# A decoder layer on one core: attention outputs stored feature-first, the softmax division moved into the cross stage

## What was changed

In the attention stage the step `o_t` is gone. ScalarE copies the undivided output of four heads, with the sums in it, into one of two buffers, and each is stored as it lies, features on partitions, 256 KB for four heads (32 rows for each head, of which 17 are used). In the cross stage a DMA loads all sums (4 x 32 heads on 128 partitions, 512 tokens), VectorE inverts them once, and they are split into two fp32r parts. `o_t` is now two fp32r matmuls with a 0/1 matrix that spread a head's inverted sum over its 16 feature rows (features are loaded in the order element first, then head, and the rows of the output weights are permuted to match). VectorE multiplies the loaded outputs with that (`div_done`), ScalarE makes `t_hi`, VectorE `t_lo`. `energies(0)` moves ahead of `o_t(0)` in the plan. Some semaphores are shared, and the first `c_lo` is ahead of GpSimd's constants.

```diff
@@ attention plan
-            at += [(t + 4 * g + 5.6, "pv", r, g), (t + 4 * g + 7.75, "o_t", r, g)]
+            at += [(t + 4 * g + 5.6, "pv", r, g), (t + 4 * g + 8.5, "o_out", r, g)]
@@ attention, sync
-                if kind == "o_t" and step[2] == GROUPS - 1:
-                    sp.wait_ge(norm_done, GROUPS * (r + 1))
-                    sp.dma_start(o_dram[r // PER_BATCH, :, (r % PER_BATCH) * FR:(r % PER_BATCH + 1) * FR].rearrange("(i p) f -> p i f", p=P),
-                                 o_n[:, r % 2]).then_inc(o_stored[r % 2], 16)
+                if kind == "o_out":
+                    g = GROUPS * r + step[2]
+                    sp.wait_ge(o_copied, g + 1)
+                    h = (HR * r + 4 * step[2]) % HEADS
+                    sp.dma_start(o_dram[r // PER_BATCH, h:h + 4].rearrange("h d t -> (h d) t"), o_sb[:, g % 2]).then_inc(o_stored[g % 2], 16)
@@ attention, scalar
-                    if g >= 1:
-                        wait_full(act, ("o_t", (g - 1) // GROUPS, (g - 1) % GROUPS))
-                    act.activation(o_sb[:], ps_o[:], ACT.Copy).then_inc(o_copied, 1)
+                    if g >= 2:
+                        act.wait_ge(o_stored[g % 2], 16 * (g // 2))
+                    act.activation(o_sb[:, g % 2], ps_o[:], ACT.Copy).then_inc(o_copied, 1)
@@ attention, vector
-                if kind == "o_t":
-                    ...
-                    dve.reciprocal(r_den[:, g % 2], heads[:, :, :, DK]).then_inc(den_done, 1)
-                    ...
-                    for i in range(TILES):
-                        last = dve.tensor_tensor(
-                            o_n[:, r % 2, i, step[2] * 64:(step[2] + 1) * 64].rearrange("p (h d) -> p h d", h=4),
-                            heads[:, i, :, 0:DK], r_den[:, g % 2, i].unsqueeze(2).broadcast_to([P, 4, DK]), ALU.mult)
-                    ...
@@ attention, tensor
-                if kind == "o_t":
-                    ...
-                    for i in range(TILES):
-                        mm = pe.transpose(ps[:, i * P:(i + 1) * P], o_sb[:, i * P:(i + 1) * P], c.id_f[:])
-                    mm.then_inc(full, 1)
@@ cross plan
-    plan = turned("o_t", 0) + energies(0) + rows("o_proj", 0) + turned("a_t", 0) + energies(1)
+    plan = energies(0) + turned("o_t", 0) + rows("o_proj", 0) + turned("a_t", 0) + energies(1)
@@ cross, sync
-            sp.dma_start(on_sb[:, 0], o_dram[0].rearrange("(i p) f -> p i f", p=P)).then_inc(on_in[0], 16)
+            def load_o(b):
+                for k in range(KC):
+                    heads = o_dram[b, k * HEADS // KC:(k + 1) * HEADS // KC]
+                    sp.dma_start(on_sb[:, b % 2, k], heads[:, 0:DK].rearrange("h d t -> d h t")).then_inc(on_in[b % 2], 16)
+
+            sp.dma_start(den[:], o_dram[:, :, DK].rearrange("b h t -> (b h) t")).then_inc(den_in, 16)
...
+            load_o(0)
             sp.dma_start(x_sb[:, 1], wo_t.rearrange("(k p) n -> p k n", p=P)).then_inc(wo_in, 16)
             sp.dma_start(x_sb[:, 0], x[0].rearrange("(i p) f -> p i f", p=P)).then_inc(x_in[0], 16)
-            sp.dma_start(on_sb[:, 1], o_dram[1].rearrange("(i p) f -> p i f", p=P)).then_inc(on_in[1], 16)
...
+                if step == ("energy", 0, TILES - 1):
+                    load_o(1)
@@ cross, scalar
+            act.activation(id_r[:], c.id_f[:].rearrange("p (g h) -> p g h", g=B * KC).unsqueeze(2)
+                           .broadcast_to([P, B * KC, DK, HEADS // KC]), ACT.Copy).then_inc(w_hi_done, 1)
...
+            weights(den[:], den_hi[:], den_inv, 1)
...
-                    act.wait_ge(full[bank], nth + 1)
+                    if kind == "o_t":
+                        act.wait_ge(div_done, KC * b + k + 1)
+                    else:
+                        act.wait_ge(full[bank], nth + 1)
...
+                    src = on_sb[:, b % 2, k] if kind == "o_t" else ps[bank][:]
+                    act.activation(t_hi[:, n % 2, k], src, ACT.Copy).then_inc(t_hi_done, 1)
@@ cross, vector
+            dve.wait_ge(den_in, 16)
+            dve.reciprocal(den[:], den[:]).then_inc(den_inv, 1)
+            dve.wait_ge(w_hi_done, 3)
+            low(den[:], den_hi[:], den_lo[:])
...
+                if kind == "o_t":
+                    n, k = turn_no[step[:2]], step[2]
+                    dve.wait_ge(full[bank], nth + 1)
+                    dve.wait_ge(on_in[b % 2], 16 * KC * (b // 2 + 1))
+                    dve.tensor_tensor(on_sb[:, b % 2, k], on_sb[:, b % 2, k], ps[bank][:], ALU.mult).then_inc(div_done, 1)
+                    for m in ((k - 1,) if 0 < k < KC - 1 else (k - 1, k) if k else ()):
+                        dve.wait_ge(t_hi_done, KC * n + m + 1)
+                        dve.tensor_tensor(t_lo[:, n % 2, m], on_sb[:, b % 2, m], t_hi[:, n % 2, m].bitcast(F32), ALU.subtract).then_inc(t_lo_done, 1)
@@ cross, tensor
+                if kind == "o_t":
+                    spread = id_r[:, KC * b + step[2]].rearrange("p d h -> p (d h)")
+                    pe.wait_ge(w_lo_done, 2)
+                    for m, part in enumerate((den_hi, den_lo)):
+                        mm = pe.matmul(out[:], spread, part[:], start=m == 0, stop=m == 1)
```

More of the change, by code:

```diff
@@ L37 @@
 ROWS_S = D // PIECES
+CONSTS = 15
 NEG = -1e30
@@ L128, in attention @@
     plan, times = attention_plan()
-    general = [s for s in plan if s[0] in ("proj_q", "proj_k", "proj_v", "max_t", "o_t", "entry_w", "entry_v", "entry_s")]
+    general = [s for s in plan if s[0] in ("proj_q", "proj_k", "proj_v", "max_t", "entry_w", "entry_v", "entry_s")]
     bank_of = {s: (n % 2, n // 2) for n, s in enumerate(general)}
     s_order = {s: n for n, s in enumerate(s for s in plan if s[0] == "score_max")}
-    vector_plan = later(plan, times, ("proj_q", "proj_k", "o_t", "entry_v", "entry_s", "split_x"), ("proj_v", "max_t", "entry_w"), 0.4)
+    vector_plan = later(plan, times, ("proj_q", "proj_k", "entry_v", "entry_s", "split_x"), ("proj_v", "max_t", "entry_w"), 0.4)
     p_order = {s: n for n, s in enumerate(s for s in plan if s[0] in ("proj_q", "proj_k"))}
@@ L154, in attention @@
         rest = sb("rest", [P, T], F32)
-        o_sb = sb("o_sb", [P, T], F32)
-        o_n = sb("o_n", [P, 2, TILES, FR], F32)
-        r_den = sb("r_den", [P, 2, TILES, 4], F32)
+        o_sb = sb("o_sb", [P, 2, T], F32)
         n_max = sb("n_max", [P, 2, HR, TILES], F32)
@@ L192, in attention @@
         x_loaded, x_hi_done = sem("x_loaded"), sem("x_hi_done")
-        x_lo_done, x_lo_pool = sem("x_lo_done"), sem("x_lo_pool")
-        const_done, ones_done, fill_done, o_cleared = sem("const_done"), sem("ones_done"), sem("fill_done"), sem("o_cleared")
+        x_lo_done = sem("x_lo_done")
+        const_done, ones_done, o_cleared = sem("const_done"), sem("ones_done"), sem("o_cleared")
         g_full = [sem(f"g_full{i}") for i in range(2)]
@@ L203, in attention @@
         m_step, e_full, exp_done = sem("m_step"), sem("e_full"), sem("exp_done")
-        pv_done, o_copied, den_done, norm_done = (
-            sem("pv_done"), sem("o_copied"), sem("den_done"), sem("norm_done"))
+        pv_done, o_copied = sem("pv_done"), sem("o_copied")
         o_stored = [sem(f"o_stored{i}") for i in range(2)]
@@ L259, in _ @@
                     sp.dma_start(x_raw[:], x_t[0].rearrange("(k p) t -> p k t", p=P)).then_inc(x_loaded, 16)
-            sp.wait_ge(fill_done, 5)
+            sp.wait_ge(const_done, 5)
             sp.dma_start(k_st[ROWS:MROWS].rearrange("o s h t -> o (s h t)").rearrange("o (n t) -> o n t", t=P),
@@ L273, in _ @@
                     sp.wait_ge(x_lo_done, r)
-                    sp.wait_ge(x_lo_pool, 1)
+                    sp.wait_ge(const_done, CONSTS + 1)
                     for i in range(2):
@@ L306, in _ @@
         def _(pool):
[L307 to L312, removed]
+            pool.memset(c.id_f[:], 0.0).then_inc(const_done, 1)
+            pool.memset(mask[:], 0.0).then_inc(const_done, 1)
+            pool.memset(after[:], 1.0).then_inc(const_done, 1)
+            pool.memset(mask_e[:], 0.0).then_inc(const_done, 1)
+            pool.memset(ones_b[:], 1.0).then_inc(const_done, 1)
+            pool.wait_ge(const_done, 5)
             pool.affine_select(out=c.id_f[:], in_=c.id_f[:], compare_op=ALU.not_equal, fill=1.0, base=0,
@@ L327, in _ @@
                                pattern=[[-1, P]], channel_multiplier=1).then_inc(const_done, 1)
-            pool.wait_ge(const_done, 6)
+            pool.wait_ge(const_done, 11)
             pool.memset(c.zeros[:], 0.0).then_inc(const_done, 1)
@@ L360, in _ @@
                     pool.wait_ge(x_hi_done, r + 1)
[L361 removed]
+                    pool.tensor_tensor(x_lo[:, KC - 1], x_raw[:, KC - 1], x_hi[:, KC - 1].bitcast(F32), ALU.subtract).then_inc(const_done, 1)
         @block.scalar
@@ L386, in _ @@
                     if r == 0 and step[2] == 0:
-                        act.wait_ge(const_done, 10)
+                        act.wait_ge(const_done, CONSTS)
```

(74 more changed lines are left out.)

32 lines of the change are left out of this document (8 added, 24 removed).

## What the kernel has to compute

```python
# attention: 32 heads of 16 features, blocks of 128 queries, each sees its own and the previous block
probs = softmax(where(valid, scores, min))              # 256 keys per block
out = einsum('bhnrc,bhncd->bhnrd', probs, vw)           # [B, H, T, dk]
out = out.transpose(0, 2, 1, 3).reshape(B, T, D)
x = layernorm(x + out @ Wo.T)
# cross: q = ctx @ Wxq.T + bxq, k = ctx @ Wxk.T + bxk
x = layernorm(x + einsum('bln,bmn->blm', x, softmax(q @ k.T)))
```

## Baseline

| | |
|---|---|
| median of 3 runs | 955.33 us |
| the profiled execution | 949.55 us, span 946.7 us, granted clock 0.89 |
| PE / PEld busy | 713.8 us (75%) / 545.6 us (58%) |
| VectorE / ScalarE / GpSimd busy | 556.8 / 334.9 / 185.9 us |
| DMA | 121.14 MB, mean 128 GB/s |

### Profiler output for the unedited kernel

How to read it: one execution, slowest core, us unless ns; L and a number is a source line. 1 busy time by engine, 2 the same in 40 slices (tenths; PEclk the granted TensorE clock), 3 DMA queues, 4 the chain that set the end, 5 groups by cost and what they waited for, 6 DMA issues and landing times. The chain is left out here.

```text
span 946.7 us, 14608 instructions
## 1 busy us (share of the span) xinstructions
PE 713.8 (75%) x4933; PEld 545.6 (58%) x4933; DVE 556.8 (59%) x1971; ACT 334.9 (35%) x589; POOL 185.9 (20%) x184
## 2 busy tenths in 40 slices
PE   4569898898989989998948788888731299999300
PEld 3437576575767657675526666666621278888300
DVE  5366666666766776667317676777649922222265
ACT  4105344343444434435623323222145433333113
POOL 2000110001012233332011010101012332231384
PEclk9789899998999999899969999999955599999755
DMA  6657566764568665544061131111035355555476
GB/s 221 134 117 157 145 146 173 172 138 139 138 164 181 131 126 108 112 83 59 25 227 63 67 93 63 45 45 44 21 136 161 105 159 167 164 166 146 123 243 210
DMA packets 68986, 121.14 MB, mean 128 GB/s; under 512 B 14067, under 2 KB 37363, under 8 KB 65843
## 3 DMA queue, kind: packets, MB, share of 16 engines
q1 hardware_dynamic: 56323, 101.08, 39.5%
q0 software_dynamic: 10288, 18.75, 8.5%
q10 hardware_dynamic: 2304, 0.40, 0.3%
HBM read 75.66 MB, written 44.04 MB: 126 GB/s over the span
## 5 line engine op out<-in xcount | busy, mean ns | idle before, releaser
L468 DVE CUSTOM_DVE_ANT_0 masked<-ps_s,mask 128x256 bf16<-128x256 f32 (+1 forms) x512 | 172.0, 386 | 131.8 <-PE ps_s L590 125.6
L404 ACT ACTIVATE probs<-ps_e 128x512 f32<-128x512 f32 (+1 forms) x256 | 125.3, 543 | 102.2 <-PE ps_e L616 87.9
L590 PE MATMUL ps_s<-k_st,q_st 96*128 96x256 bf16 (+1 forms) x512 | 88.3, 271 | 36.1 <-DVE n_max L468 26.3
L609 PE MATMUL ps_e<-q_st,k_st 99*128 99x256 bf16 (+1 forms) x512 | 93.9, 265 | 1.4 <-DMA q_st<-m_part 1.0
L1276 DVE TENSOR_TENSOR l_lo<-ps_x,l_hi 128x512 fp32r<-128x512 f32 x39 | 27.0, 691 | 98.4 <-ACT l_hi L1177 98.4
L345 POOL DMA_INDIRECT s_dram<-e_value,e_index x32 | 50.8, 1588 | 119.0 <-DMA s_dram<-e_value,e_index 106.5
L590 PEld LDWEIGHTS ps_s<-k_st,q_st 96*128 96x128 bf16 x512 | 35.9, 100 | 60.8 <-DVE n_max L468 37.9
L609 PEld LDWEIGHTS ps_e<-q_st,k_st 99*128 99x128 bf16 x512 | 48.7, 100 | 28.5 <-issue 5.7
L652 PE MATMUL ps_o<-probs,v_sb 128*17 128x256 f32 (+1 forms) x1024 | 59.9, 378 | 0.3 <-ACT probs L404 0.3
L1142 POOL DMA_INDIRECT xg<-x_dram,pair_token x39 | 38.8, 995 | 90.2 <-PE ps_x L1328 76.0
L577 PE MATMUL ps_g<-x_hi,w_hi 128*128 128x512 f32 x128 | 41.7, 452 | 15.9 <-ACT x_hi L370 11.5
(11 more groups left out here) (224 smaller groups left out, 1486.9 us busy)
## 6 DMA issues: line engine op xcount, KB each, us to landing
parts_dram<-parts SPq DMA_DIRECT2D x32, 384.0 KB, 2.6
y_dram<-s_raw SPq DMA_DIRECT2D x39, 256.0 KB, 2.0
s_dram<-x_raw SPq DMA_DIRECT2D x16, 512.0 KB, 4.8
s_raw<-s_dram SPq DMA_DIRECT2D x16, 512.0 KB, 4.1
k_st<-parts_dram SPq DMA_DIRECT2D x16, 384.0 KB, 5.8
q_st<-parts_dram SPq DMA_DIRECT2D x16, 384.0 KB, 7.4
x_raw<-in_x_t SPq DMA_DIRECT2D x4, 1024.0 KB, 12.0
k_st<-parts_dram SPq DMA_DIRECT2D x16, 256.0 KB, 7.8
```

The costliest lines, as they stand in the source:

```text
L404: act.activation(probs[:, head % SLOTS, c0:c1], ps_e[e % 3][:, 0:c1 - c0], ACT.Exp).then_inc(exp_done, 1)
L468: last = dve.tensor_tensor_reduce(out=masked[:, s % 2, n * width:(n + 1) * width], in0=ps_s[s % 2][:, n * width:(n + 1) * width], in1=mask ...
L590: mm = pe.matmul(ps[:, n * width:(n + 1) * width], q_st[0:ROWS, r % STACKS, h, i * P:(i + 1) * P], k_st[0:ROWS, r % STACKS, h, (i + 1) * P ...
L609: mm = pe.matmul(ps_e[e % 3][:, c0:c0 + width], k_st[0:MROWS, r % STACKS, h, j * P:(j + 1) * P], q_st[0:MROWS, r % STACKS, h, j * P:j * P ...
```

## On the chip

The kernel now needs 1.2% more time.

The changed kernel takes 962.28 us (median of 20 runs) against 951.54 us before (median of 20 runs, among them the three behind the 955.33 us above); the ratio is 1.0123, 95% interval 1.0102 to 1.0143. It is slower by 1.2%. The profiled execution of the changed kernel has a span of 961.3 us, that of before 946.7 us; the two executions took 963.0 and 949.55 us, so this pair is some 3 us further apart than the medians.

What follows compares the result with a forecast made beforehand. The prediction took TensorE's queue to bound the attention stage (busy over 46 of 50 us) and a serial VectorE place to cost time in cross: 955 - 24 + 19 = 950, put at 949 us, range 933 to 965.

Steps and rivals of the forecast that it cites:

- The cross stage: 19 us forecast: Cross stage: multiplications moved onto VectorE in a serial place cost 19 us, 12 for three later batches and 7 for the first.
- 4 us net for each: Cross stage, three later batches: output projection begins near 604 us instead of 598.4, low parts ready sooner; 4 us lost per batch.
- The first batch's 7 us: Cross stage, first batch: projection waits for energies and multiplications, near 514 instead of 503.9, less some 3 us; 7 us lost.
- The attention stage: 24 us forecast: Attention stage: 22 us gained from removed transposes, TensorE waits and VectorE work, plus 2 us at the stage's end.
- the stage's end: End of attention stage: transposes and division no longer stand ahead of the last store, 2 us gained.
- The other 22: Attention stage: 22 us gained from removed transposes, bank waits and VectorE work, with part of what is won returning as other waits.
- the sum of the transposes: Attention stage, TensorE: four transposes removed in each of 32 groups, 0.60 us in a row, 19 us in all.
- TensorE's 9.2 us of waits ahead of them: Attention stage: TensorE's waits before the transposes, mostly for a bank VectorE had not freed, are removed, 9.2 us.
- The relief of VectorE: Attention stage: VectorE loses 18.0 us of multiplications, and the reciprocals, which can shorten TensorE's 15.4 us of row-maxima waits.
- The forecast's own way to the other side: Attention, still paced by ScalarE and VectorE handing over banks, gains only 10 us; cross loses 25; 970 us. Slower by over 1%: 0.24.

## Review

### Why the prediction was wrong

The forecast was 949 us, 6 us less than the 955 us that it started from; measured was 962.3 us, 10.7 us more than the kernel before. It had the sign of both stages right, a gain in attention and a loss in cross, and sized both wrongly, so that their sum came out on the other side. The measured time lies near the upper end of its range, 933 to 965.

**The cross stage: 19 us forecast, 27.3 us measured. The missing term was the clock.** The forecast counted operations for the three later batches: four multiplications and two subtractions of 0.68 us each and a copy of ScalarE ahead of the output projection, which would then begin near 604 us on the time line of before. That was right: it began 5.8 us later relative to the normalisation (598.4 plus 5.8 is 604.2). The forecast took 4 us net for each, because the low parts would be ready sooner. That was right too: before the change the projection's first row took 4.75 us with its wait for them, and without that wait it takes 2.9 at the full clock. The first batch's 7 us was measured as 7.1, with the end of the energies 2.8 us nearer to the stage's first load, where the forecast had 3.

But TensorE now waits 6.8 to 8.5 us ahead of each projection. Its granted clock falls from 1.00 to the lower level (mean 0.55 over the first row of one), and the first 12 matmuls take 4.9 to 5.1 us instead of 2.9. The forecast priced the wait and took the work behind it at its old durations. With the wait filled by matmuls that compute nothing of use, the kernel took 952.2 us and the stage was 8.0 us shorter: within 0.3 us the difference of 27.3 and 19. The Trainium skill's page "TensorE: Matmul & The Clock Gate", section "HAM oscillation — how this bites in real kernels", describes this pattern for waits on DMA, a kernel in which every burst of matmuls behind such a wait begins at the lower clock. The traces here agree for waits on other engines: in the changed kernel all four projections began at the lower clock, after 6.8 to 8.5 us, and none did where the wait was 1.1 us or was filled.

**The attention stage: 24 us forecast, 14.6 us measured.** Two microseconds of it were for the stage's end, and it gave 2.0 (14.6 less 12.6). The other 22 were 12.6. The step that failed is the sum of the transposes (0.60 us for each of 32 groups, 19 us) and of TensorE's 9.2 us of waits ahead of them, taken nearly in full. With the transposes alone put back, waits and all, the stage became only 14.3 us longer. TensorE, freed of them, came sooner to the row maxima: its waits for these rose from 17.1 to 27.2 us, the longest from 1.8 to 3.4 us, so that all its idle time together fell by only 3.0 us. Its busy time fell by only 9.6 us, though the transposes' own rows are 20.4 us; the mean clock of the stage fell from 0.96 to 0.93, and the rows of the matmuls that stayed add up to 468.7 us against 460.2. How much of this the clock makes was not measured by itself. The relief of VectorE, 27.8 us of work taken away, did not show as a gain: with the transposes back but the division gone and the new stores in place, the stage ended 1.7 us later than before the change. VectorE had been idle for TensorE for 97 us of that stage; over the stage as a whole it had time to spare.

**The main cause of the outcome** is the multiplication moved to where TensorE waits for it. With the 16 multiplications left out, so that the outputs stay undivided and ScalarE makes the high parts without waiting for VectorE, the kernel took 939.9 us, 22.4 us less than the changed kernel and 1.2% less than the one before; the cross stage fell from 244.2 to 223.5 us, against 216.9 before. These 16 operations are 10.6 us of busy time. They cost twice that, because two subtractions and a copy of ScalarE line up with them ahead of each projection, and the clock falls during the wait (8 us for the four). The Trainium skill's page "VectorE: DVE Perf Modes", in its section on the TRN2 errata, gives (N+151)/0.96 ns for an fp32 addition of two tensors, 691 ns for N = 512; multiplications, subtractions and additions of that size have 679 to 692 ns in the rows here, and so the price of one was never in doubt, only its place.

The forecast's own way to the other side, attention gives 10 us and cross costs 25 us, 970 us in all, came out nearer than the forecast in both stages: measured were 14.6 and 27.3. The forecast gave 0.24 to a loss of more than 1%. Its reason for attention was right in part: TensorE does wait longer for VectorE, but for the row maxima, not for banks. It gave no cause for the 25 us, so that number was near by luck.

What stays open: 1.9 us of the profiled difference lies in the experts stage, which the change did not touch in substance; the experiments' profiles have 249.5 to 251.7 us there, so it is taken as the spread of single executions. The same holds for about 2 us of the attention stage: in the changed kernel and in three others with the same attention stage, the last copy lies between 460.0 and 462.3 us. Placing the first batch's energies ahead of its outputs was not undone by itself; without the multiplications 3.4 of that batch's 7.1 us remain, and this order and the new loads share them.

### What to carry to other kernels

Work moved off a busy engine into a later stage is priced by what waits for it there, not by its busy time: find the engine that will stand still, and count every operation that queues behind it. Where TensorE is made to wait for several microseconds that it did not wait before, look at the granted clock in the windows view, and price the matmuls behind the wait at the lower level. When an engine's work is removed in a stage that another engine paces, expect a part of it back as longer waits for the next thing. Here the removed rows add up to some 29 us and gave half of that.

### What the runs showed of the hardware

- TensorE had waited 5.01 us or more ahead of every projection that began at the low clock. In the kernel with the normalisation moved, one wait of 5.01 us was followed by four matmuls of 2.05 us and then four of 1.54 before the full clock came back; another of the same length was followed by 2.05, 1.91 and 1.91. Equal waits do not cost the same. Shorter ones can cost too: ahead of the products with the attention map, in the kernel without the multiplications, TensorE waited 2.66 us in two batches, and the four matmuls behind it took 1.16 us in one and 2.05 us in the other. The kernel before has such a slow start too, 2.04 us after a wait of 2.67.
- Adding 112 matmuls of 512 columns, 26.2 us of PE busy time, in the four waits made the kernel 10 us faster by the medians, and the stage that they stand in 8.0 us shorter.
- VectorE's reciprocal is expensive by the element: 3.35 us for 128x512, against 0.68 us for a multiplication of that size and 0.25 us for the 128x16 reciprocals of the kernel before; between the two sizes that is (3346 - 252) / 496 = 6.2 ns for each element of a row. The small ones read PSUM and the large one SBUF, so this is an estimate. Here the large one (471.67 to 475.02 us) lay under the load of the context, for which TensorE waited until 475.61 us.
